# Feed-forward weights split on GpSimd, more dummy products, one fused guess and a reordered schedule in a transformer-block kernel

### What is the reference?

```python
def _L0_cond_ref(x, conditions, weights):
    return jnp.einsum('bct,bcd->bdt', x, weights[conditions])   # x is 128x32x256

def _L0_attn_ref(x, W_qkv, W_out):                               # phi(x) = elu(x) + 1
    q, k, v = jnp.split(x @ W_qkv.T, 3, axis=-1)
    ...
    kv_cumsum = jnp.cumsum(k * v, axis=2)
    k_cumsum = jnp.cumsum(k, axis=2)
    out = q * kv_cumsum / (q * k_cumsum + EPS)
    ...
    return out @ W_out.T * HD ** (-0.5)

def _L0_cond2_ref(x, W, A, Bm, scalings, adapter_idx):
    ...
    return H + delta                                             # x W^T + scaled low-rank term

def _L0_ffn_ref(x, w_gate, w_up, w_down):
    h = silu(x @ w_gate) * (x @ w_up)
    h_sparse = _sparsify_2to4(h)
    return h_sparse @ w_down

x = x + _L0_attn_ref(_L0_cond_ref(x, ...), ...)
x = x + _L0_ffn_ref(_L0_cond2_ref(x, ...), ...)
```

### What does the change do?

- The low parts of the six feed-forward weight pieces (two each of gate, up and down) are made by GpSimd; the first gate product and the first down product wait on its semaphore.
- The first row of dummy products has 38 and not 24; a row of ten is added after the adapter of tile 0.
- ScalarE makes two of the four copies of tile 0's blocks.
- The guess is made in one logarithm and one exponential over both halves, for all tiles but the first.
- The last tile's down products go to the front's bank, and the last half to the down bank (before, the other way round).
- In the middle tiles the third gate and up product stands ahead of the second half of the down product of the tile before, and the orders on ScalarE and VectorE are changed with it; in the start-up too.

```diff
+        ffn_w_ready = sem("ffn_w_ready")
...
-        QKV_SPLIT, OUT_SPLIT, PROJ_SPLIT, GATE_UP_SPLIT, ALL_SPLIT = 2, 3, 6, 10, len(SPLITS)
+        QKV_SPLIT, OUT_SPLIT, PROJ_SPLIT = 2, 3, 6
+        GATE_UP_SPLIT, DOWN_SPLIT = 4, 6
...
             nc.gpsimd.memset(carry[:].rearrange("p (b l) -> p b l", l=C)[:, :, 0:1], 0.0).then_inc(tables_ready, 1)
 
+            for n in range(PROJ_SPLIT, len(SPLITS)):
+                raw, hi, lo, _, _ = SPLITS[n]
+                pool.wait_ge(w_hi_ready, n + 1)
+                nc.gpsimd.tensor_tensor(lo, raw, hi.bitcast(F32), ALU.subtract).then_inc(ffn_w_ready, 1)
+
...
                 if is_first(i) and b == 0:
-                    pe.wait_ge(w_ready, GATE_UP_SPLIT)
+                    pe.wait_ge(ffn_w_ready, GATE_UP_SPLIT)
                     pe.wait_ge(*freed(AHEAD, "q1"))
...
             def down(i, m):
 
                 if is_first(i) and m == 0:
-                    pe.wait_ge(w_ready, ALL_SPLIT)
+                    pe.wait_ge(ffn_w_ready, DOWN_SPLIT)
                     pe.wait_ge(*freed(AHEAD, "v1"))
-                if m == 0 and not is_first(i):
+                if m == 0 and not is_first(i) and i < TILES - 1:
 
                     pe.wait_ge(y_made, KH * i)
+                bank = front_ps if i == TILES - 1 else down_ps
 
                 for j in range(MEMB):
                     pe.wait_ge(sparse_ready, NB * i + MEMB * m + j + 1)
                     for h in range(KH):
-                        last = member(i, m, h, j, start=(m == 0 and j == 0), stop=(m == QB - 1 and j == MEMB - 1))
+                        last = member(i, m, h, j, bank, start=(m == 0 and j == 0), stop=(m == QB - 1 and j == MEMB - 1))
                     last.then_inc(down_made, 1)
 
-            def member(i, m, h, j, start, stop, c=None, bank=None):
+            def member(i, m, h, j, bank, start, stop, c=None):
                 out = slice(P * h, P * (h + 1))
                 sparse_hi, sparse_lo = sparse_pair(i, m)
-                return split_product((bank or down_ps)[:, h, columns(c)], [
+                return split_product(bank[:, h, columns(c)], [
                     (wd_hi[:, m, j, out], wd_lo[:, m, j, out], sparse_hi[:, j, columns(c)], sparse_lo[:, j, columns(c)])],
                     start=start, stop=stop)
 
             def last_down(i, c):
 
 
+                if c == 1:
+                    pe.wait_ge(y_made, KH * i)
+                bank = down_ps if c == 1 else front_ps
                 for a in range(2):
                     pe.wait_ge(sparse_ready, NB * i + MEMB * (QB - 1 + c) + 2 * (a + 1))
                     for h in range(KH):
                         for j in (2 * a, 2 * a + 1):
-                            last = member(i, QB - 1, h, j, start=c == 1 and j == 0, stop=j == MEMB - 1, c=c,
-                                          bank=front_ps if c else None)
+                            last = member(i, QB - 1, h, j, bank, start=c == 1 and j == 0, stop=j == MEMB - 1, c=c)
                         if a == 1:
                             last.then_inc(down_made, 1)
...
                 project(t, "v1")
+                gate_up(i, 2)
                 down(i - 1, 1)
-                gate_up(i, 2)
                 gate_up(i, 3)
...
-                keep_warm(front_bank(0, "cond0"), 24)
+                keep_warm(front_bank(0, "cond0"), 38)
                 cond(0)
                 project(0, "k0")
                 project(0, "v0")
                 project(0, "q0")
                 project(0, "k1")
                 project(0, "v1")
+                cond(1)
                 project(0, "q1")
-                cond(1)
                 keep_warm(front_bank(1, "k0"), 14, emptied=freed(0, "k0"))
...
                 adapted(0)
+                keep_warm(gate_ps[:, 0], 10, emptied=freed(0, "xa"))
...
+            def first_bdiag():
+                act.wait_ge(bdiag_zero, 1)
+                act.wait_ge(first_cond_in, 16 * GRP)
+                for j in range(BPG // 2, BPG):
+                    own = slice(C * j, C * (j + 1))
+                    nc.scalar.copy(bdiag[own, :, own], first_cond[own]).then_inc(first_bdiag_made, 1)
+
+            def guess_inverse(t, d=None):
+                part = halves(d)
                 if is_first(t):
                     act.wait_ge(tables_ready, 3)
-                act.wait_ge(bottom_made, KH * t + d + 1)
-                if d == 0:
-                    act.wait_ge(phi_made, 4 * (t + 1))
-                nc.scalar.activation(guess[:, d], kcs[:, d], ACT.Ln, bias=eps[:]).then_inc(ln_made, 1)
-                act.wait_ge(ln_made, KH * t + d + 1)
-                nc.scalar.activation(guess[:, d], guess[:, d], ACT.Exp, scale=-1.0).then_inc(guess_made, 1)
+                act.wait_ge(bottom_made, KH * t + through(d))
+                act.wait_ge(phi_made, 4 * (t + 1))
+                nc.scalar.activation(guess[:, part], kcs[:, part], ACT.Ln, bias=eps[:]).then_inc(ln_made, count(d))
+                act.wait_ge(ln_made, KH * t + through(d))
+                nc.scalar.activation(guess[:, part], guess[:, part], ACT.Exp, scale=-1.0).then_inc(guess_made, count(d))
...
+                if is_first(i) and b == 6:
+                    act.wait_ge(ffn_w_ready, GATE_UP_SPLIT + 1)
...
             def step(i):
...
                 phi_terms(t, 0)
                 phi_terms(t, 1)
                 sparse_hi_part(i - 1, 1, 0)
+                sparse_hi_part(i - 1, 1, 1)
                 phi_terms(t, 2)
                 phi_terms(t, 3)
-                sparse_hi_part(i - 1, 1, 1)
                 silu_set()
                 silu_gate(i, 1)
+                silu_gate(i, 2)
+                exp_ln_set()
+                guess_inverse(t)
                 magnitude(i, 0)
-                exp_ln_set()
-                guess_inverse(t, 0)
-                guess_inverse(t, 1)
                 silu_set()
-                silu_gate(i, 2)
+                silu_gate(i, 3)
                 magnitude(i, 1)
-                silu_gate(i, 3)
                 attn_hi(t, 0)
                 attn_hi(t, 1)
                 magnitude(i, 2)
                 magnitude(i, 3)
+                down_out(i - 1)
                 silu_gate(i, 4)
                 silu_gate(i, 5)
                 x1_hi_part(t, 0)
                 x1_hi_part(t, 1)
                 silu_gate(i, 6)
-                down_out(i - 1)
                 xa_hi_part(t)
                 magnitude(i, 4)
                 magnitude(i, 5)
+                sparse_hi_part(i, 0, 0)
+                h2_hi_part(t, 0)
+                sparse_hi_part(i, 0, 1)
                 silu_gate(i, 7)
-                sparse_hi_part(i, 0, 0)
-                sparse_hi_part(i, 0, 1)
-                h2_hi_part(t, 0)
                 h2_hi_part(t, 1)
                 magnitude(i, 6)
                 magnitude(i, 7)
...
             def head():
                 split_weight(0)
                 split_weight(1)
+                first_bdiag()
                 cond_hi(0)
                 exp_ln_set()
                 phi_terms(0, 0)
                 phi_terms(0, 1)
+                split_weight(2)
                 phi_terms(0, 2)
+                split_weight(3)
+                split_weight(4)
+                cond_hi(1)
                 phi_terms(0, 3)
-                split_weight(2)
-                split_weight(3)
-                cond_hi(1)
+                split_weight(5)
+                split_weight(6)
                 guess_inverse(0, 0)
-                split_weight(4)
                 guess_inverse(0, 1)
                 phi_terms(1, 0)
-                split_weight(5)
+                split_weight(7)
+                attn_hi(0, 0)
                 phi_terms(1, 1)
-                attn_hi(0, 0)
-                split_weight(6)
                 attn_hi(0, 1)
                 phi_terms(1, 2)
-                split_weight(7)
-                phi_terms(1, 3)
                 x1_hi_part(0, 0)
                 x1_hi_part(0, 1)
+                phi_terms(1, 3)
                 split_weight(8)
+                xa_hi_part(0)
                 split_weight(9)
                 split_weight(10)
-                xa_hi_part(0)
-                split_weight(11)
                 h2_hi_part(0, 0)
                 h2_hi_part(0, 1)
-                guess_inverse(1, 0)
-                guess_inverse(1, 1)
+                split_weight(11)
+                guess_inverse(1)
...
-                    nc.vector.tensor_tensor(y[:, :, cols], down_ps[:, :, cols], x1[:, :, cols],
+                    nc.vector.tensor_tensor(y[:, :, cols], front_ps[:, :, cols], x1[:, :, cols],
                                             ALU.add).then_inc(y_made, KH)
-                    nc.vector.tensor_tensor(y[:, :, other], down_ps[:, :, other], x1[:, :, other],
+                    nc.vector.tensor_tensor(y[:, :, other], front_ps[:, :, other], x1[:, :, other],
                                             ALU.add).then_inc(y_begun, 1)
                 else:
```

(93 more changed lines are left out.)

### What did one profiled run look like?

The page is one execution under the profiler, slowest core; times in us unless marked ns, Lnnn a source line. Parts: engine busy times, 40 slices in busy tenths (PEclk is TensorE's granted clock), DMA queues, the critical chain, the costliest instruction groups (busy, mean ns, idle before and its releaser), DMA issues.

```text
span 445.5 us, 5286 instructions
## 1 busy us (share of the span) xinstructions
PE 429.4 (96%) x1932; PEld 346.7 (78%) x1932; DVE 398.6 (89%) x491; ACT 247.7 (56%) x383; POOL 15.4 (3%) x20
## 2 busy tenths in 40 slices
PE   6989699999999999999999999999999999999987
PEld 2766488888788887888878887888878888788876
DVE  2499987999899898989899898998899898998996
ACT  2358454547735665639556467447646485454441
POOL 6000000000010000100001000100001000000010
PEclk9699989999999999999999999999999999999999
DMA  4950400110023100610014100411006000030013
GB/s 130 318 225 0 149 1 27 67 54 0 1 95 47 55 0 1 141 40 15 0 62 80 53 2 0 113 31 53 1 0 141 1 3 0 0 49 0 0 16 81
DMA packets 18009, 22.88 MB, mean 51 GB/s; under 512 B 5392, under 2 KB 11088, under 8 KB 17984
## 3 DMA queue, kind: packets, MB, share of 16 engines
q1 hardware_dynamic: 15104, 17.44, 11.7%
q0 software_dynamic: 2176, 4.26, 6.2%
q10 hardware_dynamic: 704, 0.85, 0.7%
HBM read 14.23 MB, written 8.32 MB: 51 GB/s over the span
## 4 chain that ended last, share of the span: by engine, by line
PE 78%; DVE 15%; issue 3%; DMA 1%; POOL 1%; ACT 0%; DVEq 0%
PE front_ps L381 9%; PE front_ps L382 8%; PE front_ps L383 8%; PE gate_ps L381 6%; PE gate_ps L382 6%; PE gate_ps L383 6%; PE up_ps L383 6%; PE up_ps L381 6%; PE up_ps L382 6%; PE down_ps L381 5%; PE down_ps L383 5%; PE down_ps L382 5%; PE front_ps L406 3%; DVE hid L997 2%; DVE xc_lo L949 2%
## 5 line engine op out<-in xcount | busy, mean ns | idle before, releaser
L699 ACT ACTIVATE silu<-gate_ps 128x512 f32<-128x512 f32 x64 | 37.8, 593 | 51.0 <-PE gate_ps L383 50.9
L381 PE MATMUL gate_ps<-h_lo,gate_hi 128*128 128x512 f32 x128 | 50.9, 398 | 2.2 <-DVE h_lo L987 2.2
L381 PE MATMUL up_ps<-h_lo,up_hi 128*128 128x512 f32 x128 | 50.4, 394 | 0.0
L382 PE MATMUL gate_ps<-h_hi,gate_lo 128*128 128x512 f32 x128 | 50.1, 392 | 0.0
L383 PE MATMUL up_ps<-h_hi,up_hi 128*128 128x512 f32 x128 | 50.1, 391 | 0.0
L383 PE MATMUL gate_ps<-h_hi,gate_hi 128*128 128x512 f32 x128 | 50.1, 391 | 0.0
L382 PE MATMUL up_ps<-h_hi,up_lo 128*128 128x512 f32 x128 | 50.1, 391 | 0.0
L997 DVE TENSOR_TENSOR hid<-silu,up_ps 128x512 f32<-128x512 f32 x64 | 43.0, 680 | 4.4 <-ACT silu L699 3.0
L381 PE MATMUL down_ps<-sparse,wd_hi 128*128 128x512 f32 (+1 forms) x120 | 45.8, 382 | 0.0
L382 PE MATMUL down_ps<-sparse,wd_lo 128*128 128x512 f32 (+1 forms) x120 | 45.8, 382 | 0.0
L383 PE MATMUL down_ps<-sparse,wd_hi 128*128 128x512 f32 (+1 forms) x120 | 45.8, 382 | 0.0
(11 more groups left out here) (182 smaller groups left out, 895.5 us busy)
## 6 DMA issues: line engine op xcount, KB each, us to landing
xcol<-in_x_cols SPq DMA_DIRECT2D x8, 512.0 KB, 4.0
xrow<-in_x_rows SPq DMA_DIRECT2D x7, 512.0 KB, 3.3
out_y<-x SPq DMA_DIRECT2D x7, 512.0 KB, 3.0
out_y<-y POOLq DMA_DIRECT2D x7, 512.0 KB, 6.2
hid<-in_w_gate SPq DMA_DIRECT2D x1, 1024.0 KB, 5.3
hid<-in_w_up SPq DMA_DIRECT2D x1, 1024.0 KB, 7.3
mag<-in_w_qkv ACTq DMA_DIRECT2D x1, 768.0 KB, 4.6
x<-in_x_rows SPq DMA_DIRECT2D x1, 512.0 KB, 5.1
```

The costliest lines, as they stand in the source:

```text
L381: nc.tensor.matmul(ps, w_hi, v_lo, start=start and n == 0, stop=False)
L382: nc.tensor.matmul(ps, w_lo, v_hi, start=False, stop=False)
L699: nc.scalar.activation(silu[:, b % 2], gate_ps[:, b % 2], ACT.Silu).then_inc(silu_made, 1)
```

### What were the times without the change?

| | before |
|---|---|
| time, median of 3 runs | 445.08 us (444.62 to 445.77) |
| profiled execution | 447.39 us, its span 445.5 us |
| TensorE busy | 429.4 us (96%) |
| VectorE busy | 398.6 us (89%) |
| ScalarE busy | 247.7 us (56%) |
| GpSimd busy | 15.4 us (3%) |
| TensorE in the chain that ended last | 78% of the span |
| VectorE in that chain | 15% of the span |

### What was expected?

TensorE was taken to set the time after the start-up, with gains to be had in the first 60 us. 2.6 + 4.6 + 1.4 + 0.8 = 9.4, less 1.4; 445.1 - 8.0 = 437.1 us, 80% range 434.5 to 440.5.

### Did it help?

The edit cost 0.97% of the run time.

The changed kernel takes 448.88 us (median of 4 runs, 448.62 to 451.43) against 444.85 us (444.37 to 445.77) for the kernel before in the same series: a ratio of 1.0097, 95% interval 1.0061 to 1.0133. It is slower by about 4 us. The spans of the two profiles differ by only 1.3 us (446.8 against 445.5), because the profiled execution of before, at 447.39 us, was 2.5 us above its median, while that of after, at 448.62 us, was near its own.

What follows compares the result with a forecast made beforehand.

Steps and rivals of the forecast that it cites:

- GpSimd does them aside: Start-up, ahead of the first gate product: moving four of VectorE's six feed-forward subtractions to GpSimd gains 4.6 us.
- The room it gave GpSimd: Last high part ready near 45 us, first gate product due near 49.5: about 4 us for each GpSimd subtraction.
- The 1.4 us that it gave back: Taken off the 9.4 us sum because a faster VectorE meets waits for ScalarE, the second blocks' load and the dummies.
- the strongest way to slower: VectorE's operations take half as long again beside GpSimd: 18 us of overlap cost 9 us, giving 446.1 us; slower 0.07.
- The first step: Start-up wait for the blocks: 14 more dummies and split copies keep the clock and shorten the wait, about 2.6 us gained.
- The third step: Ten dummies bridge TensorE's 2.24 us wait ahead of the first gate product and keep the clock: 1.4 us gained.
- The middle: Middle tiles: the changed order saves half of the 0.26 us that TensorE idles per tile, 0.8 us in all.
- the end: End of the kernel: VectorE's chain sets it and its work stays, so 0 gained.

### Why was the prediction wrong?

**The main cause.** GpSimd's six subtractions stop VectorE. In the changed kernel one VectorE operation stands beside each of them, stretched from 0.7 or 1.2 us to as much as 2.9 us, and the loss adds up to 9.7 us, 8.8 us of it ahead of the operation (h_lo) that releases the first gate product. VectorE was spared only six subtractions of 1.2 us, four of them, 4.6 us, ahead of h_lo. So the first gate product came at 58.5 us where it was at 55.9 us before. Ahead of it VectorE's long busy run began 3.3 us earlier and was spared 4.6 us, but it lost 8.8 us to the holds. It also stood idle 1.4 us (ahead of 42.07 us) for TensorE, which had waited 3.7 us for an operand that a hold had delayed and then took up to 0.63 us for a product that took 0.39 to 0.40 us before. Together that is 2.3 of the 2.6 us. In a series in which the kernel before took 445.9 us, the changed kernel with the subtractions put back on VectorE took 443.3 us, the kernel before with the subtractions alone moved to GpSimd 455.0 us, and the changed kernel with memsets, which read nothing, in their place 437.9 us. The change is slower than the kernel before by 4 us, and the hold is the whole of that and more.

**What is held.** The stretched operations have both inputs in SBUF, and those with one input from PSUM (0.69 us, 1.21 us and the 1.26 us of h_lo) ran at their usual length in the middle of a subtraction. The Trainium skill states this rule on its page "SBUF — State Buffer", section "Who interferes with whom": a VectorE instruction with two SBUF inputs contends with a GpSimd instruction that reads SBUF, not with one that only writes it. In the section "Summary: rules for kernel authors" of that page the Trainium skill adds that the second of the two to issue is blocked in full until the first has finished. The traces agree in all three points: 2.89 us beside a subtraction, 0.68 us beside a memset, and an order that decides who waits. Stretched operations end nearly their own length after GpSimd's, and one that had begun 0.07 us before a subtraction took its usual 1.20 us.

**The step that failed: "GpSimd does them aside" (4.6 us gained).** It moved four subtractions off VectorE's path ahead of the first gate product at no cost to VectorE, and so treated an idle engine as a free one. The room it gave GpSimd was right: the subtractions took 2.5 to 3.3 us each, under the 4 us allowed each, and the gate product waited for h_lo and not for them. What its sum put at nothing was what they do to VectorE in that time: 9.7 us lost, 8.8 us of it ahead of that product, against the 4.6 us spared. The 1.4 us that it gave back were for other waits. The prediction named VectorE's operations getting longer as the strongest way to slower, priced it at 9 us and 446.1 us, and gave slower 7 chances in 100. The size was nearly right (9.7 us) and the chance was not. That the size fits is in part luck: the forecast had VectorE's operations take half as long again through 18 us of overlap, and in the 18.0 us that the subtractions took, operations with two SBUF inputs stood still while those with an input from PSUM lost nothing. The trace of before could not show it, since GpSimd ran no such operation there beside VectorE; the operands that decide it stand in the code.

**The first step, longer dummy row and split block copies (2.6 us gained).** In the two profiles of before and after it held: the first block product (TensorE's product with the gathered matrices) took 1.95 us and not 3.75, and VectorE's first sum came 3.3 us earlier (16.45 against 19.77 us). But it is not a gain of every execution. With GpSimd's part alone added to the kernel before, and so with the dummies and copies of before, the wait for the blocks was 2.1 us and not 3.9, the granted clock from 10 to 20 us was 1.00 and not 0.66, and the first sum came at 16.74 us. The profile of before showed a long case of a wait that varies. And a longer row can overrun: with the subtractions back on VectorE the blocks were copied at 11.2 us, while the 38 dummies held TensorE to 12.3 us.

**The third step, ten dummies that keep the clock ahead of the first gate product (1.4 us gained).** The clock was kept, 1.00 from 50 to 60 us where it had been 0.83. A new wait of 1.46 us for silu behind it took the gain back: from the first to the third gate product it is 7.19 us, against 7.05 us before. Of that wait 0.95 us is the hold again: the VectorE operation that makes the input of the guess, which ScalarE works ahead of silu, took 2.16 us and not 1.21. With memsets in place of the subtractions there is no such wait, and the same stretch takes 5.71 us, 1.3 us less than before, so the step's 1.4 us had the right size. But with the subtractions back on VectorE the ten dummies were too few: TensorE waited 2.6 us behind them and the granted clock from 50 to 60 us was 0.83.

**The middle (0.8 us gained) and the end (0).** The direction was right and the size too small. TensorE's idle time in a middle stretch of 50 us fell from 0.26 to 0.02 us, and from the third gate product to the last tile's first one it took 337.58 us against 339.12 us, 1.5 us less. From there to the end it took 43.5 us against 43.4 us.

**The sum.** In the two profiles: 2.6 us later at the first gate product, 0.1 lost from there to the third, 1.5 gained in the middle, 0.1 lost at the end, together the 1.3 us by which the spans differ. The medians differ by 4 us, because the profiled execution of before took 2.5 us more than its median. The kernel with memsets, in which nothing holds VectorE, took 437.9 us with the first gate product at 49.3 us; the forecast was 437.1 us and 49.5 us. It shows what the sum had priced: the change with GpSimd's work free of charge to VectorE. That the times come so near is in part luck: between its profile and that of before the spans differ by 9.6 us, but the profiled execution of before was a long one.

### What carries over to other kernels?

Before work goes from a busy VectorE to an idle GpSimd, list what VectorE does in those microseconds: beside a GpSimd subtraction, operations with both inputs in SBUF stood still here, and only those with an input from PSUM ran. A 1.2 us subtraction that becomes 2.5 to 3.3 us on GpSimd then cost VectorE 0.9 to 2.2 us, 1.6 us on average, so moving it was a loss on average. Where VectorE reads PSUM or waits anyway it should gain, but no run here tried that alone. When one part of a bundle of changes sinks it, undo that part alone: the rest here was worth half a per cent.

### What did the hardware show that was not expected?

- A VectorE operation with both inputs in SBUF that meets a running GpSimd subtraction is not slowed but stopped: 0.68 us became 2.89 us, with the end about 0.55 us after GpSimd's. Beside a memset of GpSimd of the same output size (0.95 us) nothing was stretched.
- GpSimd seems to be held in turn: the two subtractions from 46.2 us on, beside a VectorE operation that had already begun, took 6.63 us together, where an early one took 2.54 us.
- The same row of 38 dummy products on TensorE took 9.93 us in one execution and 11.30 us in another, so a row cut to fit a wait does not always fit it.
